# Grouping the small attention matmuls of two tiles in a transformer block

**Profile.** One profiled execution on the slowest core, in us unless ns is written; L12 is line 12 of the kernel. 1 busy time (PEld: TensorE's weight loads), 2 busy tenths in 40 slices (PEclk: granted clock), 3 DMA queues, 4 the chain that ended last, 5 costly groups with the idle time before them and its releaser, 6 DMA issues.

```text
span 690.0 us, 20579 instructions
## 1 busy us (share of the span) xinstructions
PE 667.3 (97%) x8462; PEld 621.8 (90%) x8462; DVE 441.4 (64%) x892; ACT 308.0 (45%) x553; POOL 237.7 (34%) x327
## 2 busy tenths in 40 slices
PE   6989999999999999999999999999999999999896
PEld 5878999999999998999999999899999999899696
DVE  4585857558385764838567484856838576583564
ACT  3474526345262544526245352634526253451532
POOL 2033334233442433343243433424243243334222
PEclk9999999999999999999999999999999999999999
DMA  8653241524315152331514324151432405234001
GB/s 268 177 140 78 91 111 40 156 63 132 92 62 139 30 148 80 105 93 61 162 35 138 90 91 106 56 153 50 137 91 71 127 30 155 73 116 97 17 1 47
DMA packets 98850, 67.46 MB, mean 98 GB/s; under 512 B 55056, under 2 KB 93392, under 8 KB 98832
## 3 DMA queue, kind: packets, MB, share of 16 engines
q1 hardware_dynamic: 98832, 67.21, 33.8%
HBM read 44.25 MB, written 22.94 MB: 97 GB/s over the span
## 4 chain that ended last, share of the span: by engine, by line
PE 92%; DVE 3%; DMA 2%; issue 1%; ACT 1%; SPq 1%; POOL 0%; DVEq 0%; POOLq 0%
PE dense L376 80%; PE att L376 5%; PE scores L376 3%; PE probs_t_ps L376 2%; PE dense L418 1%; DMA qk<-in_L_cond_W_mod_dram 1%; DVE row_max L851 1%; DMA probs_t<-turned_rows 1%; DVE probs L856 1%; DMA turned_rows<-xn 0%; DVE h_lo L923 0%; PE probs_t_ps L461 0%; DVE h L893 0%; ACT gelu L696 0%; POOL h L1208 0%
## 5 line engine op out<-in xcount | busy, mean ns | idle before, releaser
L376 PE MATMUL dense<-h_hi,wqkv_hi 128*128 128x256 f32 x512 | 147.2, 287 | 1.0 <-DVE h_lo L923 1.0
L661 ACT ACTIVATE qk<-dense 128x512 f32<-128x512 f32 x128 | 76.1, 596 | 159.3 <-PE dense L376 159.3
L376 PE MATMUL dense<-h_lo,wqkv_hi 128*128 128x256 f32 x512 | 145.5, 284 | 0.0
L376 PE MATMUL dense<-h_hi,wqkv_lo 128*128 128x256 f32 x512 | 145.5, 284 | 0.0
L1200 POOL TENSOR_TENSOR probs<-probs,row_inv 128x512 f32<-128x512 f32 x64 | 71.8, 1124 | 111.6 <-DVE row_inv L864 111.6
L376 PEld LDWEIGHTS dense<-h_hi,wqkv_hi 128*128 128x128 f32 x512 | 98.9, 193 | 2.0 <-issue 1.9
L376 PEld LDWEIGHTS dense<-h_lo,wqkv_hi 128*128 128x128 f32 x512 | 98.9, 193 | 0.0
L376 PEld LDWEIGHTS dense<-h_hi,wqkv_lo 128*128 128x128 f32 x512 | 98.8, 193 | 0.0
L376 PE MATMUL dense<-w_hi,g_hi 128*128 128x256 f32 x256 | 76.8, 300 | 3.1
L661 ACT ACTIVATE att_hi<-att 128x512 fp32r<-128x512 f32 x64 | 34.9, 600 | 97.6 <-PE att L376 97.6
L696 ACT ACTIVATE gelu<-dense,b_col 128x256 f32<-128x256 f32 x128 | 53.7, 473 | 52.7 <-DVE g_lo L942 42.1
(11 more groups left out here) (105 smaller groups left out, 1565.8 us busy)
## 6 DMA issues: line engine op xcount, KB each, us to landing
probs_t<-turned_rows SPq DMA_DIRECT2D x112, 128.0 KB, 2.8
gate<-gate_rows SPq DMA_DIRECT2D x64, 128.0 KB, 3.1
turned_rows<-xn SPq DMA_DIRECT2D x14, 512.0 KB, 2.7
turned_rows<-probs SPq DMA_DIRECT2D x14, 512.0 KB, 3.5
x_ln<-in_x_dram SPq DMA_DIRECT2D x18, 256.0 KB, 2.8
x_res<-in_x_dram SPq DMA_DIRECT2D x16, 256.0 KB, 2.7
features<-x_ln SPq DMA_DIRECT2D x60, 64.0 KB, 2.2
h<-features SPq DMA_DIRECT2D x60, 64.0 KB
```

Source lines behind the costliest of these rows:

```text
L376: return nc.tensor.matmul(ps, a, b, start=start, stop=stop)
L661: nc.scalar.activation(dst, src, ACT.Copy).then_inc(made, 1)
```

**Timings so far.**

| what | value |
|---|---|
| median of three runs | 692.0 us |
| the profiled execution: time, span | 691.81 us, 690.0 us |
| TensorE (PE) busy | 667.3 us, 97% of the span |
| VectorE (DVE), ScalarE (ACT), GpSimd (POOL) busy | 441.4, 308.0, 237.7 us |
| granted TensorE clock, mean | 0.996 of full speed |
| one loop step: from 300.91 to 341.79 in the chain of waits | 40.88 us |
| mean of one 64x64 matmul of scores or attention in that step | 221 ns |
| in that step: read of tile 1's probabilities issued, its attention starts | 331.94, 340.63 us |

**Task.**

```python
mod = jax.nn.silu(c) @ W_mod + b_mod
sh_msa, sc_msa, g_msa, sh_mlp, sc_mlp, g_mlp = jnp.split(mod, 6, axis=-1)
x = x + g_msa * _attention(_modulate(_layernorm(x), sh_msa, sc_msa), W_qkv, W_out, b_out)
x = x + g_mlp * _ff(_modulate(_layernorm(x), sh_mlp, sc_mlp), W1, b1, W2, b2)
# _attention: qkv = x @ W_qkv; softmax(q k^T / 8) v per head and sequence; @ W_out + b_out
# _ff:        gelu(x @ W1 + b1) @ W2 + b2      (exact gelu)
```

**Patch.** Within the loop the order of units changes on TensorE, and with it the orders of ScalarE, VectorE and GpSimd. The scores of both tiles come one after the other behind the four value units, and attention of both tiles one after the other behind the second MLP layer. So that no group waits for the other, tile 1's scores go to `pt_ps` and `av_ps[0]`, and tile 1's attention to the banks of tile 0's scores. The layer norm of the second tile moves from the end of a step to the start of the next one. The last step keeps its order with banks of its own.

```diff
-UNITS = ["v0", "v1", "v2", "v3", "ln2t", "qk0", "qk1", "qk2", "qk3", "qk4", "ff1_0", "ff1_1", "ff1_2", "ff1_3",
-         "ff2_0", "ff2_1", "o0", "qk5", "o1", "qk6", "qk7"]
+UNITS = ["v0", "v1", "v2", "v3", "ln2t", "qk0", "qk1", "qk2", "qk3", "ff1_0", "ff1_1", "ff1_2", "ff1_3", "qk4", "qk5",
+         "ff2_0", "ff2_1", "qk6", "o0", "o1", "qk7"]
...
+        def score_bank(t, half, this):
+            return (pt_ps, av_ps[0])[half] if t == 1 and in_loop(this) else s_ps[half]
+        def att_bank(t, b, this):
+            return s_ps[b] if t == 1 and in_loop(this) else av_ps[b]
...
             def scores(t, this):
                 if t == 0:
-                    hold(pe, sub_made[3], this.before)
-                else:
-                    for half in range(2 if isinstance(this.before, int) else 1):
+                    hold(pe, att_lo_made[3], this.before)
+                elif not in_loop(this):
+                    for half in range(2):
                         pe.wait_ge(sub_made[half], this.made)
...
             def attend(t, this, sent=None):
...
-                for b in range(2):
-                    hold(pe, att_lo_made[2 * (1 - t) + b], this.before if t == 0 else this.made)
+                if in_loop(this):
+                    if t == 0:
+                        pe.wait_ge(sub_made[3], this.made)
+                else:
+                    for b in range(2):
+                        hold(pe, att_lo_made[2 * (1 - t) + b], this.before if t == 0 else this.made)
...
             def step(s):                                    # TensorE
-                values(0, this)
-                scores(0, this)
-                values(1, this)
-                values(2, this)
-                values(3, this)
-                scores(1, this)
+                for u in range(4):
+                    values(u, this)
+                for t in range(TILES):
+                    scores(t, this)
                 rows2_transposed(prev)
-                for u in range(5):
+                for u in range(4):
                     project_qk(u, nxt)
                 for u in range(4):
                     ff1(u, prev)
-                attend(0, this, sent)
+                project_qk(4, nxt)
+                project_qk(5, nxt)
                 ff2(0, prev)
                 ff2(1, prev)
-                project_out(0, this, pairs=range(0, HP))
-                attend(1, this, sent)
-                project_out(0, this, pairs=range(HP, PAIRS))
-                project_qk(5, nxt)
+                for t in range(TILES):
+                    attend(t, this, sent)
+                project_qk(6, nxt)
+                project_out(0, this)
                 project_out(1, this)
-                for u in range(6, 8):
-                    project_qk(u, nxt)
+                project_qk(7, nxt)
...
             def step(s):                                    # ScalarE
                 take_v(0, this)
-                exp(0, 0, this)
                 take_v(1, this)
                 h1_high(0, nxt)
-                exp(0, 1, this)
                 take_v(2, this)
                 act.wait_ge(v_done[3], this.made)
                 h1_high(1, nxt)
                 take_v(3, this)
+                exp(0, 0, this)
+                exp(0, 1, this)
                 take_qk(0, nxt)
+                high_part(h2_hi, h2, h2_made, h2_hi_made, prev.made)
+                take_qk(1, nxt)
+                take_qk(2, nxt)
                 exp(1, 0, this)
-                take_qk(1, nxt)
+                take_qk(3, nxt)
                 exp(1, 1, this)
-                high_part(h2_hi, h2, h2_made, h2_hi_made, prev.made)
-                for u in range(2, 5):
-                    take_qk(u, nxt)
-                for u in range(4):
+                for u in range(3):
                     gelus(u, prev)
+                take_qk(4, nxt)
+                gelus(3, prev)
+                take_qk(5, nxt)
                 for t in range(TILES):
                     for b in range(2):
                         att_high(t, b, this)
-                for u in range(5, 8):
-                    take_qk(u, nxt)
+                take_qk(6, nxt)
+                take_qk(7, nxt)
...
             def step(s):                                    # VectorE
                 scale1_in_place(dve.snap(s + 1), dve.snap(s * 64))
+                ln2_stats(1, prev)
+                ln2_rows(1, prev)
+                h1_low(0, nxt)
+                h1_low(1, nxt)
                 maxima(0, 0, this)
                 subtract(0, 0, this)
                 maxima(0, 1, this)
                 subtract(0, 1, this)
-                h1_low(0, nxt)
+                scale2(dve.snap(s - 1), prev)
                 sums(0, 0, this)
-                h1_low(1, nxt)
                 sums(0, 1, this)
                 maxima(1, 0, this)
+                h2_low(prev)
                 subtract(1, 0, this)
-                scale2(dve.snap(s - 1), prev)
                 maxima(1, 1, this)
                 subtract(1, 1, this)
                 turn_probs(0, 0, this)
+                turn_probs(0, 1, this)
                 sums(1, 0, this)
-                turn_probs(0, 1, this)
                 sums(1, 1, this)
-                h2_low(prev)
+                split_gelu(0, prev)
                 turn_probs(1, 0, this)
+                split_gelu(1, prev)
                 turn_probs(1, 1, this)
+                split_gelu(2, prev)
+                split_gelu(3, prev)
                 ln1_stats(far, loads)
+                mlp_biased(0, prev, stores)
                 dve.wait_ge(written[0], stores)
                 ln1_rows(far)
                 turn_rows1(far)
-                for u in range(4):
-                    split_gelu(u, prev)
-                att_low(0, 0, this)
-                att_low(0, 1, this)
-                mlp_biased(0, prev, stores)
                 mlp_biased(1, prev, stores)
-                att_low(1, 0, this)
-                att_low(1, 1, this)
+                for t in range(TILES):
+                    for b in range(2):
+                        att_low(t, b, this)
                 project_biased(0, this)
                 ln2_stats(0, this)
                 ln2_rows(0, this)
                 project_biased(1, this)
-                ln2_stats(1, this)
-                ln2_rows(1, this)
...
             def step(s):                                    # GpSimd
                 shift1(pool.snap(s + 1), nxt)
+                ln2_root(1, prev)
+                shift2(pool.snap(s - 1), prev)
                 normalise_probs(0, 0, this)
                 normalise_probs(0, 1, this)
-                shift2(pool.snap(s - 1), prev)
                 normalise_probs(1, 0, this)
                 normalise_probs(1, 1, this)
```

More of the change, by code:

```diff
@@ L37, with in_loop @@
 END_BANK = {"ln2t": 1, "ff1_0": 2, "ff1_1": 0, "ff1_2": 1, "ff1_3": 2, "ff2_0": 0, "ff2_1": 1}
-LAST_BANK = {"o0": 1, "o1": 0, "ff2_0": 2, "ff2_1": 0}
-def score_bank(t, half, this):
-    return half if t == 0 or isinstance(this.before, int) else (2, 0)[half]
+LAST_BANK = {"v0": 0, "v1": 1, "ln2t": 2, "v2": 0, "v3": 1, "ff1_0": 2, "ff1_1": 0, "ff1_2": 1, "ff1_3": 2,
+             "o0": 1, "o1": 0, "ff2_0": 2, "ff2_1": 0}
+def in_loop(this):
+    return not isinstance(this.before, int)
 def by_pe(this, n):
@@ L179, in dit_block_kernel @@
         pt_ps = ctx.enter_context(nc.psum_tensor("probs_t_ps", [P, HALF], F32))
-        s_ps.append(pt_ps)
         av_ps = [ctx.enter_context(nc.psum_tensor(f"att{i}", [P, HALF], F32)) for i in range(2)]
+        def score_bank(t, half, this):
+            return (pt_ps, av_ps[0])[half] if t == 1 and in_loop(this) else s_ps[half]
+        def att_bank(t, b, this):
+            return s_ps[b] if t == 1 and in_loop(this) else av_ps[b]
         cond_in, bmod_in, wmod1_in, wmod2_in, gates_w_in, consts_in = sem("cond_in"), sem("gates_w_in"), sem("bmod_in"), sem("wmod1_in"), sem("wmod2_in"), sem("consts_in")
@@ L395, in scores @@
                                 rows, at = slice(DH * h, DH * (h + 1)), DH * column_tile(h, half)
-                                last = pe_mm(s_ps[score_bank(t, half, this)][at:at + DH, i * P + b * SEQ:i * P + (b + 1) * SEQ],
+                                last = pe_mm(score_bank(t, half, this)[at:at + DH, i * P + b * SEQ:i * P + (b + 1) * SEQ],
                                              qk[rows, pair, tok], qk[rows, PAIRS + pair, tok], True, True)
@@ L399, in scores, with values @@
                                 last.then_inc(s_done[2 * t + half], 1)
-            def values(u, this):
+            def values(u, this, banks=BANK):
                 t, n = divmod(u, 2)
-                bank = BANK[f"v{u}"]
+                bank = banks[f"v{u}"]
                 hold(pe, *drained[bank])
@@ L423, in rows1_transposed, with rows2_transposed @@
                 drained[BANK["ln1t"]] = (scaled1, nxt.made)
-            def rows2_transposed(prev):
```

(80 more changed lines are left out.)

1 line of the change is left out of this document (removed).

**Effect.** Faster: a run takes 3.0% less time than it did.

| | before | after |
|---|---|---|
| median | 691.95 us (691.62 to 692.54, 4 runs) | 671.06 us (669.79 to 671.68, 4 runs) |
| ratio, 95% interval | | 0.9695 (0.9678 to 0.9712) |
| profiled execution: time, span | 691.81, 690.0 us | 671.68, 669.9 us |
| one loop step | 40.88 us | 39.33 us |
| VectorE busy | 441.4 us, 64% | 455.2 us, 68% |

The account below looks back on a forecast made before the run. TensorE, busy for 97% of the span, was taken to bound the loop. Savings of 0.7 and 0.5 us less 0.2 gave net 1.0 us per step, times 14: 14 us, less 1 for doubt: 679.0 us, range 674 to 688.

Parts of the forecast that it names:

- the second layer's late starts: Second MLP layer, now after two more query/key units: waits for GELU's low half at unit edges vanish, 0.5 us per step.
- The merged groups: Scores and attention on TensorE: four groups of 64 small matmuls become two, saving two entering/leaving pairs, 0.7 us per step.
- The new price: Second layer waits for its bank (ff1_3's GELU), as VectorE and ScalarE serve a tighter order: some 0.2 us lost.
- The rival for slower: Attention of tile 1: probabilities' DRAM round trip arrives late; 1.5 us wait a step gives about 699 us; slower 0.12.

**Why the direction was right and the size too small.**

The forecast was 679 us from 1.0 us saved per loop step; the kernel took 671.06 us and saved 1.55 us per step (40.88 to 39.33), 21.7 us over 14 steps. The main cause has two parts, both on TensorE, which is busy for 97% of the span: two entries into and exits from small-matmul groups fewer, about 0.68 us a step, and four late starts of the MLP layers gone, 1.08 us a step, less one new late start of 0.25 us. That is 1.51 of the 1.55 us. (A late start is one that comes more than the usual 0.12 us after the start of the matmul before it, as its operand or its bank is not ready; wide matmuls of 256 columns start 0.12 us apart.) Two terms of the forecast's sum failed: the second layer's late starts, put at 0.5 us and worth 0.82, and the first layer's, put at nothing and worth 0.26.

**The merged groups: right.** The forecast was 0.7 us a step for two saved pairs of entering and leaving a group of 64 small matmuls. The spacing of TensorE's starts, before against after, gives 0.36 us for the pair of scores, and with attention apart against after 0.32 for that of attention. With the two attention groups alone put apart again, each step took 0.34 us more (39.67 us). The Trainium skill, TensorEngine Tiling (Array Packing), Tiling Modes, says that changing the tiling mode, not just the tile, drains TensorE. The trace agrees: between the two tiles' groups, both of 64x64 matmuls, there is no gap, and around each group there is 0.3 us. The small matmuls differ from the wide ones in data type too (float32 against float32r), and no run changed one without the other. But four float32 transposes of 128x128 that stand between wide matmuls ahead of the loop show no such price: from the first of them to the second wide start behind them 0.56 us pass, 4 x 0.11 for themselves and the usual 0.12 (kernel with another bank at the start, 47.29 to 47.85 us). That speaks for the tiling and not the data type. With the two score groups put apart each step took 0.74 to 0.8 us more, but only 0.36 of it is this price by the spacing of starts; the rest was waits for VectorE, at one place with one VectorE order and at another with another.

**The second layer's late starts: mechanism right, size too small.** This is the first term that failed: "another 0.5 us per step" for matmuls that wait for the low half of GELU. The forecast counted two late starts, each at the first matmul that needs the next low half, 0.27 us each. Each late start also spaces the matmul after it by 0.07 to 0.08 us more, and an earlier late start in the same layer, 0.12 us in all, was overlooked; together it is 0.82 us. That VectorE's lateness caused them was shown: with only the GELU splits put ahead of the layer norm in the old kernel, all of them vanished. But 0.64 us came back in a wait for attention's low half, and that kernel took 689.81 us, 2.5 us less than the kernel before on the same chip. And with the change otherwise whole but the second layer back ahead of the two query/key units, the kernel took 701.22 us, slower than before. So with this VectorE order the unit order is needed: it puts 2.9 us of other matmuls (24 at 0.12) between GELU and its reader. Whether some other VectorE order could do without it was not tried.

**A late start that was not in the sum: the second term that failed.** The first layer lost 0.26 us in each old step, waiting for the low half of its input; VectorE now makes it earlier, 2.4 us sooner after the transposes of the layer norm start, and the start is on time. Moving only the GELU splits in the old kernel left it as it was (0.31 us between the starts), so it was another of VectorE's moves, or several; none of these was tried by itself.

**The new price: right.** The forecast was 0.2 us for the second layer waiting for its bank; it starts 0.14 us late behind the fourth GELU and its second matmul 0.11, 0.25 us a step.

**The rival for slower: did not come about, by half a microsecond.** The forecast named the trip of tile 1's probabilities through DRAM. In the changed kernel the last read is issued at 251.7 us, and the slowest takes 3.1 us:

```profile
L300 SPq DMA_DIRECT2D probs_t<-turned_rows x8: 303/432/434, 244.5 to 251.7; - x8
...
DMA to landing us min/median/max: 2.6/2.9/3.1
```

So it has landed by 254.8, and attention of tile 1 starts at 255.27. The margin is thin: with the two score groups apart, one step took 40.39 us in place of 40.1; there the last read was issued at 334.6 us, the slowest took 3.3 us, and attention of tile 1 started at 338.15, 0.30 us later than right behind tile 0's group.

**Outside the loop** the forecast had no term, and that the launch gained 20.9 us, close to the loop's 21.7, is luck: a loss at the start and a gain at the end nearly cancel. Before the first loop step the changed kernel lost: the transposes of the layer norm in that step start at 75.93 us in place of 72.23. Its new bank order puts three query/key units in a row into one bank, which is harmless in the loop and cost three waits in the prologue and the first step, 2.8 us. With one of these units in another bank there the kernel took 667.02 us. In the profiled execution a low clock at the start cost about 1.5 us more; two of the other three executions have the same mean clock, 0.996, and the third has 1.0.

The end of the launch won: from the transposes of the last loop step to the end it takes 82.3 us in place of 86.3. The rest of that loop step is 1.2 us of it. The other 2.8 us are in the last step, whose order was not kept as the description of the change says: the second value unit now stands ahead of the layer norm's transposes, and the two no longer share a bank. Before, TensorE waited there for VectorE to drain the bank; the changed kernel has no such wait:

```profile
PE dense L376 <- DVE h L893: 2.8, 1, 2.8
```

```profile
639.22 0.66 PE L418 MATMUL dense<-ident,xn 128*128 128x128 f32 x4
642.71 0.50 PE L376 MATMUL dense<-wqkv_hi,h_hi 128*128 128x512 f32 x1 [2.84 <-DVE h L893]
```

Behind that wait the granted clock of the kernel before is 0.76 and 0.90 in two windows of 5 us (641 to 651 us), which costs about 1.6 us by the starts, 0.43 us apart in place of 0.23 for some eight wide matmuls; in the changed kernel it is 1.00 throughout. Against this the changed kernel has two waits of its own in the last step, 0.63 and 0.92 us of idle time. The order and the banks of the last step were not tried apart from the rest of the change.

**What to carry to other kernels.**

When an engine is busy all the time, look at the spacing of its starts, not at its busy share or at the list of waits: in the kernel before, a wait for GELU whose idle time reads 0.12 us cost 0.35, and each group of small matmuls in another tiling mode cost about 0.34 us with no idle time at all. Put such groups together, but order the engines that feed and drain them for the new place, or the time returns as a wait elsewhere; moving VectorE's GELU splits alone gave 2.5 us of the 11.5 that the waits for them had cost. And a round-robin of banks made for a loop should be looked at again where the same units run in another order, ahead of the loop.

**What the runs showed of the hardware that was not expected.**

A start held up by a semaphore costs more than its wait: the matmul behind the held one also starts 0.07 to 0.11 us late, and 0.7 us of listed idle time cost 0.9 us. The rows show how: idle time is counted from the end of the matmul before, 0.28 us after its start, while an unhindered one starts 0.12 us after it. So the listed 0.12 us of a wait for GELU are 0.12 + 0.16 + 0.07 = 0.35 us of lost starts. The granted clock can also differ between executions of one program: its mean was 0.996 in three executions of the changed kernel and 1.0 in the fourth. From 46 to 51 us it was 0.66 in the profiled execution, a mean of stretches at 1.2 and at 2.4 GHz, after a window in which TensorE had been busy for 2.62 of 5 us. In the kernel with attention apart, whose start is the same, it stayed at 1.00 after 2.66 of 5 us. The difference is 1.5 us, about a third of what one pair of groups is worth in the whole loop.
